# The first matrix of a mixture's expert as stationary operand, copied to a fixed buffer

## The chip, the cores and the metric

The kernel runs on one core of a Trainium2 chip, in one launch. The metric is device time in microseconds (us). All data are fp32. A core has five engines with queues of their own: TensorE (PE, with its weight loads shown apart as PEld), VectorE (DVE), ScalarE (ACT), GpSimd (POOL) and SyncE (SP), which here issues plain DMAs. They meet only at semaphores.

## What is computed

Two transformer layers run over 8 x 256 tokens of width 256. The change touches only the last step, a mixture of 8 experts of which each token uses two:

```
h = relu(einsum('btc,ech->bteh', x, W1) + b1)          # W1: 8 x 256 x 1024
expert_out = einsum('bteh,ehc->btec', h, W2) + b2      # W2: 8 x 1024 x 256
topk_scores, topk_idx = top_k(gate_scores, 2)
top_probs = softmax(topk_scores)
out = sum(take(expert_out, topk_idx) * top_probs)      # then + x and layernorm
```

The kernel computes only the two chosen experts of each token.

## The kernel before

`expert_mixture` first scores all 2048 tokens on the gate, gives each token two slots in an array of 39 tiles of 128 rows (sorted by expert, padded so that a tile has one expert), and scatters the rows there by indirect DMA (`x_slots`). Meanwhile the DMA queues load both matrices of all eight experts into SBUF (`x_w`: w1 and w2). The table `te` holds the expert of each tile; every engine that needs it reads it from SBUF into a register with `value_load` and indexes w1, w2 or a bias with that register.

The tile loop then runs 39 times (`TILES`), with these parts on TensorE, in program order of turn i:

- **up(i)**, L1852: the tile's 128 tokens, already transposed (`xtT`, 2 chunks of 128 channels), are the stationary operand, and 512 columns of w1 stream past them. Two halves of two chunks give 4 calls. The result stands as tokens x 1024 hidden values in PSUM banks 0 and 1.
- **rows(i+1)**, L1835: 2 transposes of the next tile's rows; ScalarE copies them to `xtT` (L1892).
- **down(i-1)**, L1863: 8 calls, each with a 128-wide chunk of the previous tile's `hT` stationary and 256 columns of w2 streaming, into bank 4 or 5.
- **turn(i)**, L1870: since down needs the hidden values transposed, VectorE copies both halves of up(i) to SBUF (`raw`, L1998), and 8 transposes bring them to banks 2 and 3. From there ScalarE applies bias and relu in 8 operations (L1907) and writes `hT`.

VectorE also adds the second bias to each finished down (L2005, tile `y`), and SyncE stores `y` to DRAM. After tile 38, GpSimd gathers each token's two rows back, and VectorE combines and normalizes them. An fp32 call shows as two matmul records, each with a weight load, and a transpose shows as one. Below, up, rows, down and turn mean these parts, and "w(i)" the new copy of tile i's w1.

Of the kernel before, what the change touches and what calls it, by code (L numbers as in the profile page):

```python
# [14 lines left out]
fp32 = mybir.dt.float32  # L15
# [4 lines left out]
ALU = mybir.AluOpType  # L20
# [3 lines left out]
P = 128  # L24
B, T, D = 8, 256, 256
N_STATE = 64
DC = D // P
# [1657 lines left out]
def expert_mixture(nc, ctx, io, x3, xs, ys, out, ident):  # L1685
# [7 lines left out]
    FT = F // P  # L1693
    GRP, NG = 4, NTB // 4
    TILES = xs.shape[0] // P
    HALF = F // 2
    KH = FT // 2
    XR = 4
    GR = 8
# [3 lines left out]

    sg = Signals(nc, ctx, "x")
    acc = sb("x_acc", [P, NTB, D])
    xTr = sb("x_Tr", [P, 2, DC, GRP * P])
    w1, w2 = sb("x_w1", [P, E, DC, F]), sb("x_w2", [P, E, FT, D])
    xt, xtT = sb("x_xt", [P, XR, D]), sb("x_xtT", [P, 2, DC, P])
    raw = sb("x_raw", [P, 2, HALF])
    hT = sb("x_hT", [P, 2, FT, P])  # L1710
    y = sb("x_y", [P, 2, D])
    pair = sb("x_pair", [P, GR, 2, D])
    wg, bg = sb("x_wg", [P, DC, E]), sb("x_bg", [P, E])
    b1r, b1c = sb("x_b1r", [E * FT, P]), sb("x_b1c", [P, E * FT])
    b2b = sb("x_b2b", [P, E, D])
# [14 lines left out]
    with nc.Block() as block:  # L1730
# [61 lines left out]
        @block.tensor  # L1792
        def _(pe):
            mm, tr = nc.tensor.matmul, nc.tensor.transpose

            def group_t(g):
                pe.wait_ge(sg(f"x_in{g}"), 16)
                if g >= 2:
                    for c in range(DC):
                        pe.wait_ge(sg(f"xT{c}"), g - 1)  # L1800
                for c in range(DC):
                    for k in range(GRP):
                        last = tr(ps[g % 2 * 2 + c][:, k * P:(k + 1) * P], acc[:, g * GRP + k, c * P:(c + 1) * P],
                                  ident[:, :])
                    last.then_inc(sg("xT_full"), 1)

            def scores(g):
                for c in range(DC):
                    pe.wait_ge(sg(f"xT{c}"), g + 1)
                for k in range(GRP):  # L1810
                    tb = g * GRP + k
                    for c in range(DC):
                        last = mm(ps[4][:, tb * E:(tb + 1) * E], xTr[:, g % 2, c, k * P:(k + 1) * P], wg[:, c, :],
                                  start=c == 0, stop=c == DC - 1)
                last.then_inc(sg("scores_full"), 1)

            group_t(0)
            pe.wait_ge(sg("small"), 48)
            tr(ps[6][:, 0:E * FT], b1r[:, :], ident[0:E * FT, 0:E * FT]).then_inc(sg("b1_full"), 1)
            for g in range(NG):  # L1820
                if g + 1 < NG:
                    group_t(g + 1)
                scores(g)
            pe.wait_ge(sg("constants"), 4)
            pe.wait_ge(sg("both"), 1)
            flat = both[:, :, :].rearrange("p t e -> p (t e)")
            mm(ps[5][:, 0:NTB * E], before[:, :], flat, start=True, stop=True)
            mm(ps[5][:, NTB * E:2 * NTB * E], ones[:, :], flat, start=True, stop=True).then_inc(sg("counts_full"), 1)

            def rows_t(i):  # L1830
                pe.wait_ge(sg(f"xt_in{i % XR}"), 16 * (i // XR + 1))
                if i >= 2:
                    pe.wait_ge(sg("xtT"), i - 1)
                for c in range(DC):
                    last = tr(ps[6 + i % 2][:, c * P:(c + 1) * P], xt[:, i % XR, c * P:(c + 1) * P], ident[:, :])  # L1835
                last.then_inc(sg("xt_full"), 1)

            pe.wait_ge(sg("b1"), 1)
            rows_t(0)
            pe.wait_ge(sg("te"), 1)  # L1840
            pe.wait_ge(sg("w_in"), 16 * (2 * E + 1))
            expert = None
            for i in range(TILES + 1):
                last_expert = expert
                if i < TILES:
                    expert = pe.value_load(te[0:1, i:i + 1], min_val=0, max_val=E - 1)
                    pe.wait_ge(sg("xtT"), i + 1)
                    if i:
                        pe.wait_ge(sg("raw"), 2 * i)
                    for h in range(2):  # L1850
                        for c in range(DC):
                            last = mm(ps[h][:, :], xtT[:, i % 2, c, :],  # L1852
                                      w1[:, bass.ds(expert, 1), c, h * HALF:(h + 1) * HALF],
                                      start=c == 0, stop=c == DC - 1)
                        last.then_inc(sg("up_full"), 1)
                if i + 1 < TILES:
                    rows_t(i + 1)
                if i:
                    pe.wait_ge(sg("hT"), FT * i)
                    if i >= 3:  # L1860
                        pe.wait_ge(sg("y"), i - 2)
                    for f in range(FT):
                        last = mm(ps[4 + (i - 1) % 2][:, 0:D], hT[:, (i - 1) % 2, f, :],  # L1863
                                  w2[:, bass.ds(last_expert, 1), f, :], start=f == 0, stop=f == FT - 1)
                    last.then_inc(sg("down_full"), 1)
                if i < TILES:
                    for h in range(2):
                        pe.wait_ge(sg("raw"), 2 * i + h + 1)
                        for k in range(KH):
                            last = tr(ps[2 + h][:, k * P:(k + 1) * P], raw[:, h, k * P:(k + 1) * P], ident[:, :])  # L1870
                        last.then_inc(sg("hT_full"), 1)

        @block.scalar
        def _(act):
            sc = nc.scalar
            for g in range(NG):
                if g >= 2:
                    act.wait_ge(sg("scores_full"), g - 1)
                act.wait_ge(sg("xT_full"), DC * g + 1)
                sc.copy(xTr[:, g % 2, 0, :], ps[g % 2 * 2][:, :]).then_inc(sg("xT0"), 1)  # L1880
            act.wait_ge(sg("b1_full"), 1)
            sc.copy(b1c[:, :], ps[6][:, 0:E * FT]).then_inc(sg("b1"), 1)
            act.wait_ge(sg("shifted"), 1)
            sc.activation(pr[:, :, :], lo[:, :, :], ACT.Exp).then_inc(sg("exps"), 1)
            act.wait_ge(sg("two"), 1)
            sc.activation(dd[:, :], m2[:, :], ACT.Exp).then_inc(sg("exps"), 1)

            def rows_in(i):
                act.wait_ge(sg("xt_full"), i + 1)
                if i >= 2:  # L1890
                    act.wait_ge(sg("up_full"), 2 * (i - 1))
                sc.copy(xtT[:, i % 2, :, :], ps[6 + i % 2][:, 0:D].rearrange("p (c t) -> p c t", c=DC))\  # L1892
                    .then_inc(sg("xtT"), 1)

            rows_in(0)
            act.wait_ge(sg("te"), 1)
            act.wait_ge(sg("b1"), 1)
            for i in range(TILES):
                if i + 1 < TILES:
                    rows_in(i + 1)  # L1900
                expert = act.value_load(te[0:1, i:i + 1], min_val=0, max_val=E - 1)
                if i >= 2:
                    act.wait_ge(sg("down_full"), i - 1)
                for f in range(FT):
                    if f % KH == 0:
                        act.wait_ge(sg("hT_full"), 2 * i + f // KH + 1)
                    sc.activation(hT[:, i % 2, f, :], ps[2 + f // KH][:, f % KH * P:(f % KH + 1) * P], ACT.Relu,  # L1907
                                  bias=b1c[:, bass.ds(expert * FT + f, 1)]).then_inc(sg("hT"), 1)

        @block.vector  # L1910
        def _(dve):
# [77 lines left out]
            v.tensor_copy(te[:, :], tef[:, :]).then_inc(sg("te"), 1)  # L1989
            dve.wait_ge(sg("te"), 1)  # L1990
            dve.wait_ge(sg("w_in"), 16 * (2 * E + 1))
            for i in range(TILES + 1):
                if i < TILES:
                    for h in range(2):
                        dve.wait_ge(sg("up_full"), 2 * i + h + 1)
                        if i:
                            dve.wait_ge(sg("hT_full"), 2 * (i - 1) + h + 1)
                        v.tensor_copy(raw[:, h, :], ps[h][:, :]).then_inc(sg("raw"), 1)  # L1998
                if i:
                    j = i - 1  # L2000
                    expert = dve.value_load(te[0:1, j:j + 1], min_val=0, max_val=E - 1)
                    dve.wait_ge(sg("down_full"), i)
                    if j >= 2:
                        dve.wait_ge(sg(f"y_out{j % 2}"), 16 * (j // 2))
                    v.tensor_tensor(y[:, j % 2, :], ps[4 + j % 2][:, 0:D], b2b[:, bass.ds(expert, 1), :]  # L2005
                                    .rearrange("p o d -> p (o d)"), ALU.add).then_inc(sg("y"), 1)
            for tb in range(1, NTB, 2):
                two = (tb - 1, tb)
                for k, share in ((0, m1), (1, dd)):
# [65 lines left out]
```

## Time and profile before

| | |
|---|---|
| median of 3 runs | 1537.91 us (1537.15 to 1542.62) |
| the profiled execution, its time | 1533.47 us |
| its span in the trace | 1531.7 us |
| busy: PE, PEld, DVE, ACT, POOL | 1111.0, 741.1, 735.2, 481.5, 165.7 us |
| tile loop, first up to last down | from 1151.95 to 1468.5 us of the span |

Times in rows are us from the start of the span. "Busy" counts an engine's instructions, and ends of matmuls are modelled, so starts tell more than ends. PEclk is the clock that TensorE was granted, as a share of 2.4 GHz: 1.00 is 2.4 GHz, 0.50 is 1.2 GHz. In a group of instructions, the time in brackets is the engine's idle time before it and what ended that.

### The profile page before, as it was taken

Reading aid. Unit: us, or ns where it says so; the run is one execution under the profiler, and the core shown is the slowest. Engines: PE = TensorE matmul, PEld = TensorE weight load, DVE = VectorE, ACT = ScalarE, POOL = GpSimd, SP = SyncE. Lnnn points to the kernel's source line nnn. Section 1 sums busy time; section 2 is a strip of 40 time slices with the busy share of each in tenths; the row PEclk is TensorE's granted clock in tenths of the full one; section 3 lists DMA queues with packets and bytes.
Section 4 is the critical chain, followed back from the end, with each engine's and each line's share of the span. In section 5 each row is a group of like instructions: output and inputs, shape, how many; then the busy total and the mean of one; then the engine's idle time right before and its main releaser. Section 6 shows DMA issues by size and latency. Waiting matters only on the chain. (4 is left out here: it accounts for less than half of the span.)

```text
span 1531.7 us, 21860 instructions
## 1 busy us (share of the span) xinstructions
PE 1111.0 (73%) x7926; PEld 741.1 (48%) x7926; DVE 735.2 (48%) x1746; ACT 481.5 (31%) x971; POOL 165.7 (11%) x219
## 2 busy tenths in 40 slices
PE   1012597888898979998988996873509999999920
PEld 0011364544565446664556654742505776667720
DVE  7996244566444676448665564243301222222236
ACT  1000132345444434363535542420002323333210
POOL 3781100000000000000000000000070000000043
PEclk9999998788899989699978897975559999999975
DMA  8011102000003000020001200102941101111023
GB/s 252 0 29 29 38 13 69 15 1 14 1 29 100 4 15 1 15 90 28 1 1 42 90 1 14 56 0 87 377 181 35 35 28 35 35 35 35 25 79 96
DMA packets 65479, 77.99 MB, mean 51 GB/s; under 512 B 14960, under 2 KB 57600, under 8 KB 65248
## 3 DMA queue, kind: packets, MB, share of 16 engines
q1 hardware_dynamic: 61040, 63.08, 12.9%
q0 software_dynamic: 4336, 13.50, 2.7%
q8 instruction: 68, 1.11, 0.3%
q14 instruction: 35, 0.29, 0.1%
HBM read 55.86 MB, written 20.71 MB: 50 GB/s over the span
## 5 line engine op out<-in xcount | busy, mean ns | idle before, releaser
L1407 DVE TENSOR_REDUCE mx<-scores_ps 128x4 f32<-128x1024 f32 (+1 forms) x160 | 187.1, 1169 | 137.6 <-PE scores_ps L891 92.6
L1230 ACT ACTIVATE pt<-turned_ps 128x1024 f32<-128x1024 f32 (+1 forms) x160 | 157.9, 987 | 148.6 <-PE turned_ps L913 102.9
L1852 PE MATMUL x_ps<-x_w,x_xtT 128*128 x312 | 142.6, 600 | 0.8 <-ACT x_xtT L1892 0.5
L1863 PE MATMUL x_ps<-x_w,x_hT 128*128 x624 | 141.2, 379 | 2.1 <-ACT x_hT L1907 2.1
L1998 DVE COPY x_raw<-x_ps 128x512 f32<-128x512 f32 x78 | 54.0, 692 | 167.4 <-PE x_ps L1852 167.4
L1907 ACT ACTIVATE x_hT<-x_ps,x_b1c 128x128 f32<-128x128 f32 x312 | 84.9, 383 | 142.2 <-PE x_ps L1870 142.2
L1863 PEld LDWEIGHTS x_ps<-x_w,x_hT 128*128 128x128 f32 x624 | 115.6, 190 | 16.8 <-issue 2.7
L841 POOL COPY vpad<-v 128x64 f32<-128x64 f32 x64 | 16.3, 286 | 738.0 <-PE ps L952 595.0
L903 PE MATMUL turned_ps<-q,k 32*128 32x256 f32 x512 | 73.6, 363 | 24.6 <-DVE mx L1407 13.9
L351 PE MATMUL s_ps<-s_pw,s_cs 64*32 64x64 f32 x512 | 15.8, 310 | 102.1 <-DVEq L298 96.0
L903 PEld LDWEIGHTS turned_ps<-q,k 32*128 32x128 f32 x512 | 45.7, 210 | 84.2 <-issue 49.4
L1852 PEld LDWEIGHTS x_ps<-x_w,x_xtT 128*128 128x128 f32 x312 | 57.0, 193 | 58.6 <-issue 58.6
L952 PE MATMUL ps<-pt,vpad 128*32 128x256 f32 x1024 | 82.1, 446 | 0.8 <-issue 0.8
L2005 DVE TENSOR_TENSOR x_y<-x_ps,x_b2b 128x256 f32<-128x256 f32 x39 | 16.6, 425 | 123.4 <-PE x_ps L1863 123.4
L891 PE MATMUL scores_ps<-k,q 32*128 32x256 f32 x512 | 73.0, 364 | 2.0 <-DVE mx L1407 1.2
L1788 POOL DMA_INDIRECT x_pair<-y_slots,x_slot x32 | 31.7, 991 | 333.4 <-DMA y_slots<-x_y 324.0
L1113 PE MATMUL ps<-wexp,hid 128*128 128x256 f32 x256 | 61.6, 397 | 7.0 <-issue 7.0
L351 PEld LDWEIGHTS s_ps<-s_pw,s_cs 64*32 64x32 f32 x512 | 12.5, 143 | 104.2 <-DVEq L298 52.6
L1101 PE MATMUL ps<-tt_b,wexp 128*128 128x256 f32 x256 | 61.1, 392 | 2.1 <-DVE tt_b L1465 1.4
L913 PE MATMUL turned_ps<-mrow,pick 32*128 32x512 f32 x256 | 58.0, 436 | 0.0
L1113 PEld LDWEIGHTS ps<-wexp,hid 128*128 128x128 f32 x256 | 49.8, 199 | 16.8 <-issue 9.9
L1101 PEld LDWEIGHTS ps<-tt_b,wexp 128*128 128x128 f32 x256 | 48.5, 194 | 12.1 <-issue 3.5
(352 smaller groups left out, 2044.4 us busy)
## 6 DMA issues: line engine op xcount, KB each, us to landing
wexp<-in_L_ffn_w SPq DMA_DIRECT2D x16, 1024.0 KB, 5.4
x_w<-in_L_ffn_W SPq DMA_DIRECT2D x16, 1024.0 KB
x_slots<-s_zero POOLq DMA_DIRECT2D x1, 4992.0 KB, 20.1
x_xt<-x_slots SPq DMA_DIRECT2D x39, 128.0 KB, 2.1
y_slots<-x_y SPq DMA_DIRECT2D x39, 128.0 KB, 1.7
ha<-h SPq DMA_DIRECT2D x16, 256.0 KB, 3.1
h<-s_out SPq DMA_DIRECT2D x32, 64.0 KB, 1.8
x<-hb SPq DMA_DIRECT2D x8, 256.0 KB, 2.5
```

The costliest lines, as they stand in the source:

```text
L891: last = mm(bank[:, qb * T:(qb + 1) * T], q1[r, u.bb, u.tile, qb * P:(qb + 1) * P], k1[r, u.bb, u.tile, :], start=True, stop=True)
L903: mm(bank[:, kt * T:(kt + 1) * T], k1[r, v.bb, v.tile, kt * P:(kt + 1) * P], q1[r, v.bb, v.tile, :], start=kt == 0, stop=False, skip_group ...
L913: mm(bank[:, :].rearrange("p (k n) -> p k n", k=2), which, rows.unsqueeze(1).to_broadcast([32, 2, T]), start=False, stop=True, skip_group_ ...
L952: last = mm(rows[:, 0:T], vpad[:, (pads[w.group] - 1) % 2, kt, w.n, :], data[:, kt * T:(kt + 1) * T], start=kt == 0, stop=kt == 1)
L1101: last = mm(bank[:, (f % 2) * T:(f % 2 + 1) * T], w1[:, c, f * P:(f + 1) * P], mv_[c], start=c == 0, stop=c == DC - 1)
L1113: last = mm(bank[:, 0:D], hid[:, e, f, bb * P:(bb + 1) * P], w2[:, f, :], start=f == 0, stop=f == FT0 - 1)
L1230: sc.activation(pt[v.index // 2 % (PT_RING // 2)][:, :, 0:wide], turned_ps[:, :, 0:wide], ACT.Exp)\
L1407: v.tensor_reduce(mx[:, u.group % 2, 0:blocks, u.n:u.n + 2].rearrange("p b n -> p n b"), scores_ps[:, :, 0:blocks * (P if u.causal else T) ...
L1852: last = mm(ps[h][:, :], xtT[:, i % 2, c, :], w1[:, bass.ds(expert, 1), c, h * HALF:(h + 1) * HALF], start=c == 0, stop=c == DC - 1)
L1863: last = mm(ps[4 + (i - 1) % 2][:, 0:D], hT[:, (i - 1) % 2, f, :], w2[:, bass.ds(last_expert, 1), f, :], start=f == 0, stop=f == FT - 1)
L1907: sc.activation(hT[:, i % 2, f, :], ps[2 + f // KH][:, f % KH * P:(f % KH + 1) * P], ACT.Relu, bias=b1c[:, bass.ds(expert * FT + f, 1)]).t ...
L1998: v.tensor_copy(raw[:, h, :], ps[h][:, :]).then_inc(sg("raw"), 1)
```

## The change

W1 changes its role in up. In turn i, 16 calls (8 chunks f of 128 hidden columns by 2 chunks of channels) each take a 128 x 128 block of w1 as stationary operand, while the tile's 128 tokens stream. The result is hidden x tokens already, so the copy to `raw` and the 8 transposes are gone, and ScalarE reads up's own banks (0, 1 for even tiles, 2, 3 for odd). The blocks are read from a buffer at a fixed address, `w1s`, with two places; VectorE copies the expert's whole w1 (128 x 2048 elements) into it, w(i), for each tile. The buffer, and new places for two others, share memory that is not in use at that time.

```diff
+    w1s = sb("x_w1s", [P, 2, DC, F])
-    raw = sb("x_raw", [P, 2, HALF])
...
                     pe.wait_ge(sg("xtT"), i + 1)
-                    if i:
-                        pe.wait_ge(sg("raw"), 2 * i)
-                    for h in range(2):
+                    pe.wait_ge(sg("w1_now"), i + 1)
+                    if i >= 2:
+                        pe.wait_ge(sg("hT"), FT * (i - 1))
+                    for f in range(FT):
                         for c in range(DC):
-                            last = mm(ps[h][:, :], xtT[:, i % 2, c, :],
-                                      w1[:, bass.ds(expert, 1), c, h * HALF:(h + 1) * HALF],
-                                      start=c == 0, stop=c == DC - 1)
-                        last.then_inc(sg("up_full"), 1)
+                            last = mm(ps[2 * (i % 2) + f // KH][:, f % KH * P:(f % KH + 1) * P],
+                                      w1s[:, i % 2, c, f * P:(f + 1) * P],
+                                      xtT[:, i % 2, c, :], start=c == 0, stop=c == DC - 1)
+                        if f % KH == KH - 1:
+                            last.then_inc(sg("up_full"), 1)
...
-                if i < TILES:
-                    for h in range(2):
-                        pe.wait_ge(sg("raw"), 2 * i + h + 1)
-                        for k in range(KH):
-                            last = tr(ps[2 + h][:, k * P:(k + 1) * P], raw[:, h, k * P:(k + 1) * P], ident[:, :])
-                        last.then_inc(sg("hT_full"), 1)
...
-            for i in range(TILES + 1):
-                if i < TILES:
-                    for h in range(2):
-                        dve.wait_ge(sg("up_full"), 2 * i + h + 1)
-                        if i:
-                            dve.wait_ge(sg("hT_full"), 2 * (i - 1) + h + 1)
-                        v.tensor_copy(raw[:, h, :], ps[h][:, :]).then_inc(sg("raw"), 1)
+            def take_w1(i):
+                expert = dve.value_load(te[0:1, i:i + 1], min_val=0, max_val=E - 1)
+                if i >= 2:
+                    dve.wait_ge(sg("up_full"), 2 * (i - 1))
+                v.tensor_copy(w1s[:, i % 2], w1[:, bass.ds(expert, 1)].rearrange("p o c f -> p (o c) f"))\
+                    .then_inc(sg("w1_now"), 1)
+
+            take_w1(0)
+            for j in range(TILES):
+                if j + 1 < TILES:
+                    take_w1(j + 1)
+                expert = dve.value_load(te[0:1, j:j + 1], min_val=0, max_val=E - 1)
+                dve.wait_ge(sg("down_full"), j + 1)
```

What stands in the queues can be read from the built programs. This is VectorE in the steady tile loop before, from one `y` to the next (a TENSOR_LOAD and the ISA rows behind it are one `value_load` and its address arithmetic):

```order
L2005 TENSOR_TENSOR x_y<-x_ps4,x_b2b 128x256
L1998 COPY x_raw<-x_ps0 128x512 [waits x_hT_full,x_up_full]
L1998 COPY x_raw<-x_ps1 128x512 [waits x_hT_full,x_up_full]
L2001 TENSOR_LOAD x_te
L2001 ISA x2
L2005 ISA [waits x_down_full]
L2005 TENSOR_TENSOR x_y<-x_ps5,x_b2b 128x256
```

The same stretch after the change, from `y` of tile 0 to `y` of tile 1; the copy in it is w(2):

```order
L2004 TENSOR_TENSOR x_y<-x_ps4,x_b2b 128x256
L1990 TENSOR_LOAD x_te
L1990 ISA x2
L1993 ISA [waits x_up_full]
L1993 COPY x_w1s<-x_w1 128x2048
L2000 TENSOR_LOAD x_te
L2000 ISA x2
L2004 ISA [waits x_down_full]
L2004 TENSOR_TENSOR x_y<-x_ps5,x_b2b 128x256
```

The two copies to `raw` have become one copy four times as wide, and it now stands with its own register load between the `y` of one tile and the `y` of the next.

TensorE before, from the last turn of one tile to the first call of down in the next:

```order
L1870 MATMUL x_ps3<-ident,x_raw 128x128 [waits x_raw]
L1870 MATMUL x_ps3<-ident,x_raw 128x128 x3
L1846 TENSOR_LOAD x_te
L1846 ISA x2
L1852 ISA [waits x_raw,x_xtT]
L1852 MATMUL x_ps0<-x_w1,x_xtT 128x512
L1852 ISA
L1852 MATMUL x_ps0<-x_w1,x_xtT 128x512
L1852 ISA
L1852 MATMUL x_ps1<-x_w1,x_xtT 128x512
L1835 MATMUL x_ps6<-ident,x_xt 128x128 [waits x_xtT,x_xt_in2]
L1863 REGISTER_ALU [waits x_hT]
```

And after the change, from the last call of down to the first of the next down:

```order
L1866 MATMUL x_ps4<-x_w2,x_hT 128x256
L1847 TENSOR_LOAD x_te
L1847 ISA x2
L1854 MATMUL x_ps0<-x_xtT,x_w1s 128x128 [waits x_hT,x_w1_now,x_xtT]
L1854 MATMUL x_ps0<-x_xtT,x_w1s 128x128 x7
L1854 MATMUL x_ps1<-x_xtT,x_w1s 128x128 x8
L1836 MATMUL x_ps7<-ident,x_xt 128x128 [waits x_xtT,x_xt_in3]
L1836 MATMUL x_ps7<-ident,x_xt 128x128
L1866 ISA [waits x_hT]
L1866 MATMUL x_ps5<-x_w2,x_hT 128x256
```

The transposes that stood between down and the next up are gone, so up follows down directly, and its first call waits for the copy (`x_w1_now`). This up is that of tile 2 and takes w(2); the down ahead of it is that of tile 0.

## Rows read from the trace of the kernel before

**Rows 1.** The page, a group of instructions: busy us, mean ns, idle before.
```profile
L1998 DVE COPY x_raw<-x_ps 128x512 f32<-128x512 f32 x78 | 54.0, 692 | 167.4 <-PE x_ps L1852 167.4
```

**Rows 2.** A stretch of the loop: PE, PEld, DVE, ACT, POOL busy us; PEclk, DMA.
```profile
1160.00:1200.00 40.00, 40.00 (x172) 27.88 (x171) 9.04 (x15) 12.38 (x45) 0.00 (x0) 1.00 0.09 27
```

**Rows 3.** Chain that ended last, one tile of it: start, us, engine, line.
```profile
1367.21 3.44 PE x_ps L1852 x8
1370.86 3.46 PE x_ps L1863 x16
1374.32 0.87 PE x_ps L1870 x8
1375.19 3.44 PE x_ps L1852 x8
```

**Rows 4.** Timeline of one down and its `y`: start, us, engine, line, count.
```profile
1242.96 3.62 PE L1863 MATMUL x_ps<-x_w,x_hT 128*128 x16
1246.73 0.42 DVE L2005 TENSOR_TENSOR x_y<-x_ps,x_b2b 128x256 f32<-128x256 f32 x1 [3.09 <-PE x_ps L1863]
```

**Rows 5.** VectorE's register load: ns min/median/max, starts; and a copy beside it.
```profile
1242.95 0.69 DVE L1998 COPY x_raw<-x_ps 128x512 f32<-128x512 f32 x1 [1.02 <-PE x_ps L1852]
L2001 DVEq TENSOR_LOAD <-x_te x2: 301/303/305, 1243.0 to 1250.9; - x2
L2001 DVEq SEQ_ASSERT  x2: 23/23/23, 1243.5 to 1251.5; - x2
L2005 DVEq FUSED_REGOPS  x2: 57/57/57, 1246.6 to 1254.6; - x2
```

**Rows 6.** VectorE, SBUF to SBUF, 512 elements, one and two inputs: ns min/median/max.
```profile
L1598 DVE TENSOR_SCALAR g<-g x4: 426/426/429, 513.4 to 1008.1; 128x512 f32<-128x512 f32 x4
L1599 DVE SCALAR_TENSOR_TENSOR g<-g x4: 684/684/685, 513.7 to 1008.4; 128x512 f32<-128x512 f32 x4
```

**Rows 7.** Timeline of weight loads with short streams (64 columns), elsewhere in the program.
```profile
565.85 0.97 PEld L1177 LDWEIGHTS ps<-vg,g 128*128 128x128 f32 x8
565.96 1.00 PE L1177 MATMUL ps<-vg,g 128*128 128x64 f32 x8
```

**Rows 8.** Timeline of a restart of TensorE behind a VectorE operation.
```profile
962.11 0.69 DVE L1465 COPY tt_b<-ps 128x512 f32<-128x512 f32 x1 [1.24 <-PE ps L1008]
963.08 6.77 PEld L1101 LDWEIGHTS ps<-tt_b,wexp 128*128 128x128 f32 x32 [1.25 <-ACT tt_b L1239]
963.11 7.14 PE L1101 MATMUL ps<-tt_b,wexp 128*128 128x256 f32 x32 [1.04 <-DVE tt_b L1465]
```

**Rows 9.** The clock where TensorE has gaps; columns as in rows 2; below, a wait.
```profile
365.00:400.00 35.00, 27.33 (x252) 14.60 (x254) 17.83 (x33) 16.08 (x25) 1.25 (x6) 0.71 0.00 1
391.70:394.90 3.20, 1.49 (x20) 0.93 (x19) 0.86 (x2) 1.96 (x4) 0.00 (x0) 1.00 0.00 0
395.10:398.30 3.20, 3.20 (x30) 1.36 (x22) 0.98 (x3) 0.82 (x2) 0.41 (x2) 0.50 0.00 0
1006.00:1023.00 17.00, 13.72 (x54) 6.57 (x56) 9.08 (x18) 8.10 (x17) 0.00 (x0) 1.00 0.00 0
393.49 0.35 PE L903 MATMUL turned_ps<-q,k 32*128 32x256 f32 x1 [1.71 <-ACT pt L1230]
```

**Rows 10.** Timeline of the loop's start and end on TensorE and VectorE.
```profile
1151.95 5.77 PE L1852 MATMUL x_ps<-x_w,x_xtT 128*128 x8 [0.55 <-ACT x_xtT L1892]
1159.38 3.70 PE L1852 MATMUL x_ps<-x_w,x_xtT 128*128 x8 [0.23 <-issue]
1454.86 3.60 PE L1852 MATMUL x_ps<-x_w,x_xtT 128*128 x8
1468.68 0.42 DVE L2005 TENSOR_TENSOR x_y<-x_ps,x_b2b 128x256 f32<-128x256 f32 x1 [6.20 <-PE x_ps L1863]
```

**Rows 11.** The wait ahead of the loop: `te` written, then the DMA load.
```profile
1107.59 0.17 DVE L1989 CAST x_te<-x_tef 1x39 int32<-1x39 f32 x1
1120.00:1130.00 10.00, 0.00 (x0) 0.00 (x0) 0.00 (x0) 0.00 (x0) 7.56 (x9) 0.50 0.33 120
```

More of the change, by code:

```diff
@@ L1695, in expert_mixture @@
     TILES = xs.shape[0] // P
-    HALF = F // 2
     KH = FT // 2
@@ L1705, in expert_mixture @@
     acc = sb("x_acc", [P, NTB, D])
-    xTr = sb("x_Tr", [P, 2, DC, GRP * P])
+    with ExitStack() as early:
+        xTr = early.enter_context(nc.sbuf_tensor("x_Tr", [P, 2, DC, GRP * P], fp32))
+    with ExitStack() as late:
+        pair = late.enter_context(nc.sbuf_tensor("x_pair", [P, GR, 2, D], fp32))
+    w1s = sb("x_w1s", [P, 2, DC, F])
     w1, w2 = sb("x_w1", [P, E, DC, F]), sb("x_w2", [P, E, FT, D])
     xt, xtT = sb("x_xt", [P, XR, D]), sb("x_xtT", [P, 2, DC, P])
-    raw = sb("x_raw", [P, 2, HALF])
     hT = sb("x_hT", [P, 2, FT, P])
     y = sb("x_y", [P, 2, D])
-    pair = sb("x_pair", [P, GR, 2, D])
     wg, bg = sb("x_wg", [P, DC, E]), sb("x_bg", [P, E])
@@ L1905, in _ @@
                     if f % KH == 0:
-                        act.wait_ge(sg("hT_full"), 2 * i + f // KH + 1)
-                    sc.activation(hT[:, i % 2, f, :], ps[2 + f // KH][:, f % KH * P:(f % KH + 1) * P], ACT.Relu,
+                        act.wait_ge(sg("up_full"), 2 * i + f // KH + 1)
+                    sc.activation(hT[:, i % 2, f, :], ps[2 * (i % 2) + f // KH][:, f % KH * P:(f % KH + 1) * P], ACT.Relu,
                                   bias=b1c[:, bass.ds(expert * FT + f, 1)]).then_inc(sg("hT"), 1)
@@ L1991, in _ @@
             dve.wait_ge(sg("w_in"), 16 * (2 * E + 1))
-            for i in range(TILES + 1):
-                if i < TILES:
-                    for h in range(2):
-                        dve.wait_ge(sg("up_full"), 2 * i + h + 1)
-                        if i:
-                            dve.wait_ge(sg("hT_full"), 2 * (i - 1) + h + 1)
-                        v.tensor_copy(raw[:, h, :], ps[h][:, :]).then_inc(sg("raw"), 1)
[L1999 to L2006, printed above, removed]
+            def take_w1(i):
[10 more added lines that the diff above has]
+                dve.wait_ge(sg("down_full"), j + 1)
+                if j >= 2:
+                    dve.wait_ge(sg(f"y_out{j % 2}"), 16 * (j // 2))
+                v.tensor_tensor(y[:, j % 2, :], ps[4 + j % 2][:, 0:D], b2b[:, bass.ds(expert, 1), :]
+                                .rearrange("p o d -> p (o d)"), ALU.add).then_inc(sg("y"), 1)
             for tb in range(1, NTB, 2):
```

## Prediction

> **What bounds the kernel now.** I read the stretches of the tile loop first. In [rows 2] TensorE is busy for the whole 40 us at granted clock 1.00, and VectorE for 9 of them: TensorE sets the pace, and its work there is the time. The chain of waits says the same [rows 3]. One tile is 3.44 (up) + 3.46 (down) + 0.87 (turn) plus the 0.21 of rows that lies between the first two, and the next up starts 7.98 us after the last (1375.19 - 1367.21). VectorE's copies to `raw` (692 ns, [rows 1]) lie beside down and cost nothing. So a change can gain only by taking TensorE work away, and loses whatever time TensorE now has to wait.
>
> **What goes.** The 8 transposes are 0.87 us of a tile. The two copies to `raw` were hidden. ScalarE's relu (8 operations) stays, only fed earlier: it had the following up as cover, and gets the whole of down and the wait as well.
>
> **What up costs now.** The products are as many: 8 records of 512 columns before, 32 records of 128 columns now. Down streams 256 columns a record, at (3.62 - 0.38) / 15 = 0.216 us from start to start [rows 4], so 128 columns want 0.108. But each record has its own weight load, and there are 32 instead of 8. Where streams were short (64 columns, 0.054), 8 loads took 0.97 us, the last of them 0.19, thus (0.97 - 0.19) / 7 = 0.111 a load, and the matmuls kept that pace (8 in 1.00) [rows 7]. So loads and streams ran side by side, and the load sets the pace. Bounds: 32 x 0.108 = 3.46, and 32 x 0.12 = 3.84 if the two, now nearly equal, get in each other's way. I take 0.1125: 3.60, +0.16 against 3.44.
>
> The Trainium skill has a rule against this (TensorE: Matmul & The Clock Gate, section "Measured speedup vs the span model"): a weight load overlaps a running matmul only when it goes to other row groups of the array. By that rule a 128-row load would queue behind every stream, and up would be about 7 us. The trace disagrees: in [rows 7] load and stream, both over all 128 rows, would by it have taken 0.111 + 0.054 = 0.165 each and took 0.111. It stays as a rival.
>
> **The wait that comes in.** The copy is meant to be a tile ahead; the queues decide. VectorE's order is w(2), y(1), w(3), y(2): behind y(j) comes w(j+2). And y(j) waits for down(j). TensorE's order is up(j+1), rows, down(j), up(j+2), and up(j+2) waits for w(j+2). So the copy can begin only when down(j) is over, and up(j+2) is the very next work of TensorE. Nothing is left to cover the copy; the free second place of `w1s` doesn't help, since the copy is queued behind y. This holds for up(2) to up(38), 37 times. Its price, in the order of the chain:
>
> - from the last matmul start of down to y: 1242.96 + 15 x 0.216 = 1246.20, y starts 1246.73 [rows 4], 0.53; without 0.22 that the matmul itself takes, 0.31.
> - the register load of w. It can run beside y, as the one at 1243.0 ran beside the copy that had started at 1242.95 [rows 5]; it ended at 1243.5 + 0.02, and the address step takes 0.057: 0.65 after the start of y. That is later than y itself (0.42), so 0.65 counts.
> - the copy, 2048 elements. The trace has no such wide copy from SBUF to SBUF on VectorE. Nearest are 512 elements with one input, 426 ns, and with two inputs, 684 ns [rows 6]. If the first runs at twice the rate, 258 ns of it are data and 168 fixed. Then the copy is 4 x 258 + 168 = 1.20 us, and at the slow rate 4 x 516 + 168 = 2.23. It has one input, like the first row: I take 1.20, and keep 2.23 as a rival.
> - the release of TensorE: the copy at 962.11 + 0.69 = 962.80, first weight load 963.08 [rows 8], 0.28; I take 0.25. The first stream follows its load by some 0.15 (32 records spaced 0.216 that end at 970.25 began near 963.2).
>
> The sum is 0.31 + 0.65 + 1.20 + 0.25 + 0.15 = 2.56 us, 2.1 to 2.9 by its small parts.
>
> The Trainium skill says of such copies (VectorE: DVE Perf Modes, section "Mode 2×_2P — use both read ports for one tensor") that fp32 from SBUF to SBUF with one source makes two results a cycle. At its 0.96 GHz that is an estimated 1.07 us of data, near the 1.03 worked out above; no run so far shows this copy.
>
> A tile is then 7.98 - 0.87 + 0.16 + 2.56 = 9.83 us at full clock, +1.85.
>
> **What the wait does to the clock.** So far TensorE never pauses in the loop and has clock 1.00 [rows 2]. Elsewhere it pauses, and the clock suffers: in the 35 us from 365 on, PE is busy for 78% of the time and the mean clock is 0.71; a wait of 1.71 us ends at 393.49, and the next stretch, though full of work, has 0.50 [rows 9]. Against that, 17 us with PE busy for 81% show 1.00 throughout. The new loop works 7.27 of 9.83 us, 74%, in waits of 2.56 us, so I expect drops. A drop at 0.50 over the 3.2 us of the row loses 1.6 us of work; up(0), which starts at half clock, took 5.60 from its start to the next rows against 3.44, 2.2 lost [rows 10] (its record span of 5.77 less the usual overhang of 0.17). Unlike the stretch at 365, the loop then has over 7 us of unbroken work to win the clock back. How often it falls can't be read from here: between never and at each tile. I take every second tile at 1.9: +0.95 a tile.
>
> **The sum.** Ahead of the loop nothing moves: `te` is there at 1107.8 and the big loads are over by about 1120 to 1130, where DMA falls from full to a third [rows 11], so w(0) and w(1) are done long before TensorE starts at 1151.95. Start: up(0) 5.8, rows 0.22, up(1) 3.6, rows 0.22, down(0) 3.45, wait 2.56 put up(2) at 1167.8; before it was 1159.38 + 7.98 = 1167.4 [rows 10]. +0.4. From up(2) to up(38) there are 36 tiles: 36 x 1.85 = +66.6, and 36 x 0.95 = +34.2 for the clock. End: before, 1454.86 to y(38) at 1468.68 is 13.8, in which TensorE waits for the relu; now up 3.6, down(37) 3.45, which covers the relu, and down(38) with its way to y, 3.24 + 0.53, 10.8. -3.0. Together +98.2 against the execution with 1533.47 us, so 1631.7; the median of the runs is 4.4 above it: **1636 us**.
>
> **The rivals.**
>
> *The same wait, and the clock holds.* The 17 us at 1.00 speak for it. Without the 34: 1602. Chance 0.16.
>
> *The clock falls at each tile, or stays down.* At 2.2 a tile, 1681; with the mean of 0.71, the 7.27 us of work take 10.2, and it is 36 x 3.0 instead of 34: 1708. Chance 0.05 for the latter.
>
> *The copy runs at one result a cycle:* +1.03 at 37 waits, 1674. 0.07.
>
> *Loads and streams take turns:* up is 32 x 0.219 = 7.0, +3.4 at 39 tiles, 1602 + 133 = 1735 and up. The skill's rule speaks for it, [rows 7] against it. 0.05.
>
> *Faster: the copy is hidden.* If w(j+2) went ahead while down(j) runs, only the 0.87 less 0.16 would count: 36 x -0.71, and -3.0: 1537.9 - 28.6 = 1509. For that the wait would have to be gone; it decides at 0.71, where wait and saving cancel. y alone, with the way to it, is 0.73 already. Since both queues are in order and the semaphores are explicit, 0.04. Between, no change: 0.01.
>
> **How the numbers follow.** My forecast, with some falls of the clock, has 0.62, and its own range is 1605 to 1680. With the warm case and its small terms at their low ends (1.5 instead of 1.85 a tile: 1589), and the slow copy, the range is 1585 to 1685. Two runs of this kernel differ by up to 0.35%, so 0.5% is about what can be told from no change. Faster 0.04, same 0.01, slower 0.95.
>
> **What would show it.** In the new trace: VectorE's copy of 128x2048, 1.2 us long, starts some 0.65 after each y; the first weight load of up has over 2 us of idle time before it, ended by that copy; tiles 9.8 us apart at full clock and longer where PEclk is 0.5; 32 records of up in about 3.6. Wrong it would be if copies started while down runs, if up's records were 0.2 apart, or if the copy took over 2 us.

## The result and the profile after

| | before | changed |
|---|---|---|
| median | 1540.26 us (4 runs, 1537.15 to 1544.17) | 1623.99 us (4 runs, 1616.22 to 1625.61) |
| profiled execution, span | 1531.7 us | 1623.8 us |
| first to last `y`, in the profile | 301.8 us | 381.2 us |

The changed kernel takes 1.0537 times as long (95% interval 1.0496 to 1.0577). It is slower by 84 us where 98 were forecast, and 1624 lies in the range of 1585 to 1685. (The forecast started from the three runs of before that were known then, median 1537.91; 1540.26 is with a fourth.)

Two groups of the page; [rows 1] has the copy that stood there before:

```profile
L1854 PE MATMUL x_ps<-x_xtT,x_w1s 128*128 128x128 f32 x1248 | 168.9, 300 | 84.7 <-issue 83.6
L1993 DVE COPY x_w1s<-x_w 128x2048 f32 x39 | 47.8, 1227 | 29.4 <-issue 29.4
```

Up now has 85 us of idle time ahead of it, where up in the loop before had next to none (0.8 us at the loop's start). The page puts it down to "issue", since it names no releaser for this wait. The timeline over one tile shows what TensorE waits for (start, us, engine, line; the time in brackets is idle time ahead):

```profile
1246.85 3.62 PE L1866 MATMUL x_ps<-x_w,x_hT 128*128 x16
...
1250.61 0.42 DVE L2004 TENSOR_TENSOR x_y<-x_ps,x_b2b 128x256 f32<-128x256 f32 x1 [9.36 <-PE x_ps L1866]
...
1251.37 1.23 DVE L1993 COPY x_w1s<-x_w 128x2048 f32 x1 [0.34 <-issue]
...
1252.67 3.65 PEld L1854 LDWEIGHTS x_ps<-x_xtT,x_w1s 128*128 128x128 f32 x32 [2.61 <-issue]
1252.70 3.81 PE L1854 MATMUL x_ps<-x_xtT,x_w1s 128*128 128x128 f32 x32 [2.24 <-issue]
...
1256.35 0.38 PE L1836 MATMUL x_ps<-ident,x_xt 128*128 128x128 f32 x2
```

It is the chain of the prediction in its order: down, `y`, copy, up. The copy ends at 1252.60, the first weight load starts at 1252.67. The register load runs between y and the copy; VectorE's own rows show it from 1250.6 to 1251.2:

```profile
L1990 DVEq TENSOR_LOAD <-x_te x2: 302/302/302, 1250.6 to 1260.4; - x2
L1990 DVEq SEQ_ASSERT  x2: 23/23/23, 1251.2 to 1260.9; - x2
```

The chain that ended last, which in [rows 3] was up, down, turn without a gap:

```profile
1252.70 3.81 PE x_ps L1854 x32
1256.73 3.46 PE x_ps L1866 x16
1260.18 2.24 issue
1262.42 3.81 PE x_ps L1854 x32
```

That is a tile of 9.72 us (1262.42 - 1252.70) instead of 7.98. One tile in three is longer. Its up reads, and the stretches at the start of it and behind it (columns as in [rows 2]):

```profile
1241.36 5.44 PE L1854 MATMUL x_ps<-x_xtT,x_w1s 128*128 128x128 f32 x32 [2.25 <-issue]
```

```profile
1241.50:1244.70 3.20, 3.20 (x16) 3.20 (x17) 0.00 (x0) 0.00 (x0) 0.00 (x0) 0.50 0.08 26
1245.00:1272.00 27.00, 20.43 (x135) 18.20 (x133) 4.92 (x6) 7.63 (x27) 0.00 (x0) 1.00 0.08 25
```

The clock is at 0.50 over these 3.2 us and then back at 1.00 for two tiles and more. Up is 5.44 instead of 3.81 us, 1.63 more. From y to y I count 11 such tiles, of 11.3 us each, together 17.6 us over the usual; two more take 10.1, for a reason that wasn't looked for.

The 39 y of the changed kernel and, as measure for later, those of e1_copy_first (ns min/median/max, first and last start in us; the changed kernel first):

```profile
L2004 DVE TENSOR_TENSOR x_y<-x_ps,x_b2b x39: 424/425/426, 1179.0 to 1560.1; 128x256 f32<-128x256 f32 x39
```

```profile
L2005 DVE TENSOR_TENSOR x_y<-x_ps,x_b2b x39: 424/425/426, 1168.1 to 1439.4; 128x256 f32<-128x256 f32 x39
```

From first to last y, the loop grew by 79.4 us against the 301.8 of before, and this is nearly all that the change did. Behind the last y lie 63.0 us before and 63.6 after. The other 12.0 us between the two profiles arose ahead of the first y, almost all where the programs are the same: the first up starts at 1151.95 before and at 1163.98 after. In the profiles below it starts anywhere between 1153 and 1164. So I compare loops, from first to last y, wherever a few microseconds matter.

### The profile page after: what moved, and what is told of

The parts are those of the page before. It is cut to its first block and busy times, and to the rows that moved or that the text cites. A ratio compares the mean times of both kernels' runs of the same rounds, so it can differ in the third digit from the quotient of the medians.

```text
span 1623.8 us, 22994 instructions
## 1 busy us (share of the span) xinstructions
PE 1120.3 (69%) x8550; PEld 815.9 (50%) x8550; DVE 728.9 (45%) x1707; ACT 481.2 (30%) x971; POOL 167.9 (10%) x219
## 5 line engine op out<-in xcount | busy, mean ns | idle before, releaser
L1854 PE MATMUL x_ps<-x_xtT,x_w1s 128*128 128x128 f32 x1248 | 168.9, 300 | 84.7 <-issue 83.6
L1854 PEld LDWEIGHTS x_ps<-x_xtT,x_w1s 128*128 128x128 f32 x1248 | 162.5, 214 | 99.1 <-issue 97.3
L2004 DVE TENSOR_TENSOR x_y<-x_ps,x_b2b 128x256 f32<-128x256 f32 x39 | 16.6, 425 | 348.0 <-PE x_ps L1866 348.0
L1889 ACT COPY x_xtT<-x_ps 128x256 f32<-128x256 f32 x39 | 14.5, 372 | 326.1 <-PE x_ps L1836 326.1
L1993 DVE COPY x_w1s<-x_w 128x2048 f32 x39 | 47.8, 1227 | 29.4 <-issue 29.4
```

Source lines behind the costliest of these rows:

```text
L1854: last = mm(ps[2 * (i % 2) + f // KH][:, f % KH * P:(f % KH + 1) * P], w1s[:, i % 2, c, f * P:(f + 1) * P], xtT[:, i % 2, c, :], start=c = ...
L1993: v.tensor_copy(w1s[:, i % 2], w1[:, bass.ds(expert, 1)].rearrange("p o c f -> p (o c) f"))\
```

## The experiments

All are built from the changed kernel. "Loop" is the time from the first to the last y in the profiled execution, and "usual tile" the distance of two y there at full clock; each profile is of one execution. The ratio is to runs of the kernel before that were taken along with each experiment, with medians of 1544.93 us for the first four experiments and 1542.01 for e6 and e7.

| | median, us | ratio to before (95%) | usual tile, us | loop, us |
|---|---|---|---|---|
| before | 1540.26 | | 7.98 | 301.8 |
| changed | 1623.99 | 1.054 (1.050 to 1.058) | 9.72 | 381.2 |
| e1_copy_first | 1515.04 | 0.981 (0.976 to 0.986) | 7.25 | 271.3 |
| e2_half_copy | 1582.40 | 1.027 (1.021 to 1.033) | 9.19 | 345.6 |
| e3_filler | 1598.94 | 1.037 (1.032 to 1.043) | 9.70 | 363.0 |
| e5_no_copy | 1511.70 | 0.980 (0.975 to 0.984) | 7.25 | 271.3 |
| e6_register_early | 1589.07 | 1.029 (1.023 to 1.035) | 9.29 | 347.3 |
| e7_copy_twice | 1507.06 | 0.976 (0.972 to 0.980) | 7.25 | 271.3 |

### The copy ahead of y

```diff
             take_w1(0)
+            take_w1(1)
             for j in range(TILES):
-                if j + 1 < TILES:
-                    take_w1(j + 1)
+                if j + 2 < TILES:
+                    take_w1(j + 2)
```

> The changed kernel with one move on VectorE: w(j+2) now stands ahead of y(j) instead of behind it, so it can run while down(j-1) or up(j+1) still runs; nothing else differs and both buffer places still suffice. My theory (the copy is exposed only because it is queued behind y): TensorE never waits in the loop, a tile takes 3.6 + 0.2 + 3.45 = 7.25 us instead of 9.72, the granted clock stays at 1.00, and 37 tiles give back some 107 us of the changed kernel: 1512 to 1520, below the kernel before. Rival 1 (up itself is dearer, loads and streams getting in each other's way once there is no wait between tiles): up 3.8 to 4.2 and 1525 to 1540. Rival 2 (the wide copy beside running matmuls slows them or is slowed itself): tiles of 7.5 or more and a copy well over 1.23 us. Rival 3 (the wait isn't the copy's): the time stays near 1624.

The loop's stretch from 1180 to 1440, and the timeline of a tile:

```profile
1180.00:1440.00 260.00, 259.26 (x1776) 243.76 (x1774) 57.44 (x71) 90.90 (x322) 0.00 (x0) 1.00 0.12 36
```

```profile
1240.04 3.76 PEld L1854 LDWEIGHTS x_ps<-x_xtT,x_w1s 128*128 128x128 f32 x32
1240.25 3.73 PE L1854 MATMUL x_ps<-x_xtT,x_w1s 128*128 128x128 f32 x32
...
1240.56 0.42 DVE L2005 TENSOR_TENSOR x_y<-x_ps,x_b2b 128x256 f32<-128x256 f32 x1 [5.25 <-PE x_ps L1866]
...
1241.32 1.23 DVE L1993 COPY x_w1s<-x_w 128x2048 f32 x1 [0.34 <-issue]
...
1243.82 0.38 PE L1836 MATMUL x_ps<-ident,x_xt 128*128 128x128 f32 x2
```

TensorE is busy for 259.26 of the 260 us and its clock stays at 1.00. The row of the copy is the same as before the move, 0.76 us behind a y and 1.23 long, only it is now the copy for one tile later, so TensorE already has its blocks and runs on beside it. 109.9 us of loop are gained by the place of one call (37 waits of 2.47 make 91.4, the long tiles 17.6 and 0.7), with the same two buffer places, and the kernel is about 2% faster than the one before (0.976 to 0.986 of its time). The theory holds; rival 1 falls with up at 3.57 (1243.82 - 1240.25), rivals 2 and 3 as well.

### Half the copy, in the place of the change

```diff
-                v.tensor_copy(w1s[:, i % 2], w1[:, bass.ds(expert, 1)].rearrange("p o c f -> p (o c) f"))\
-                    .then_inc(sg("w1_now"), 1)
+                n = F if i < 2 else F // 2
+                v.tensor_copy(w1s[:, i % 2, :, 0:n], w1[:, bass.ds(expert, 1), :, 0:n]
+                              .rearrange("p o c f -> p (o c) f")).then_inc(sg("w1_now"), 1)
```

> The changed kernel in its own order, but from tile 2 on the copy takes only half of the hidden columns (1024 elements instead of 2048); the other half of the stationary blocks is that of tiles 0 and 1, so this computes something else and only the time counts. My theory: the copy takes 0.69 instead of 1.23 us, the wait at up shrinks by the same 0.54, and 37 of them are 20 us: 1604; if the clock then falls less often, up to 20 us more is gained, down to 1585. Rival (TensorE waits for something other than the copy, such as the register load or y): 1618 to 1624.

The copy's group from 1160 on, and the stretch from 1180 to 1440:

```profile
L1994 DVE COPY x_w1s<-x_w 128x1024 f32 x37 | 25.7, 694 | 13.3 <-issue 13.3
```

```profile
1180.00:1440.00 260.00, 211.54 (x1406) 191.00 (x1405) 31.32 (x56) 71.21 (x252) 0.00 (x0) 0.99 0.10 29
```

The copy is shorter by 0.53 us (1227 - 694 ns) and so is the tile (9.72 - 9.19): every nanosecond of the copy is on the path. The loop is 35.6 us shorter: 37 x 0.53 = 19.6, and the other 16 are almost all the clock's, since one tile (of 11.2) is long instead of 11. The median of 1582 is 3 us below the lower figure that I gave, well within what the stages ahead of the loop vary by.

### Work for TensorE in the wait

```diff
+                    if i >= 2:
+                        for _ in range(4):
+                            mm(ps[6 + i % 2][:, D:2 * D], ident[:, :], w2[:, 0, 0, :], start=True, stop=True)
                     pe.wait_ge(sg("w1_now"), i + 1)
```

> The changed kernel in its own order with 4 extra matmuls of 256 columns (1.7 us at full clock, results unused) put on TensorE ahead of each up's wait for the copy, from tile 2 on. They lie in the wait of 2.5 us, so the chain over VectorE is as long as it was. My theory of the clock term (every third tile has its up at half clock because of the waits): the granted clock stays 1.00 through the loop, tiles are 9.7 us apart without exception, and 12 x 1.6 = 19 us are gained: 1600 to 1606. Rival (the clock falls at such intervals whatever TensorE does in the wait, or the filler delays up): 1620 to 1640.

The stretch, and the timeline from the filler to up:

```profile
1180.00:1440.00 260.00, 246.76 (x1550) 220.77 (x1549) 44.59 (x54) 67.63 (x240) 0.00 (x0) 1.00 0.09 28
```

```profile
1240.47 1.89 PE L1851 MATMUL x_ps<-x_w,ident 128*128 128x256 f32 x8
...
1241.54 1.23 DVE L1996 COPY x_w1s<-x_w 128x2048 f32 x1 [0.33 <-issue]
...
1242.82 3.84 PE L1857 MATMUL x_ps<-x_xtT,x_w1s 128*128 128x128 f32 x32 [0.46 <-DVE x_w1s L1996]
```

Up still waits for the copy, now by name, and the tile stays at 9.70. But there is no long tile left: the loop is 18.2 us shorter than that of the change, where 11 long tiles had cost 17.6. Adding 148 useless matmuls saved what the falls of the clock had cost. The theory holds, and the clock's part of the loss is measured by itself. (The median is 1 us below the range that I gave.)

### No copy

```diff
-                    pe.wait_ge(sg("w1_now"), i + 1)
+                    pe.wait_ge(sg("w1_now"), min(i + 1, 2))
...
             take_w1(0)
+            take_w1(1)
             for j in range(TILES):
-                if j + 1 < TILES:
-                    take_w1(j + 1)
```

> The changed kernel with the copy done for tiles 0 and 1 only; from tile 2 on up reads whatever stands in the two places and waits for nothing from VectorE. It computes something else; only the time counts. It is the loop with the new up and without any copy: 7.25 us a tile and 1510 to 1518. My theory: e1_copy_first takes the same time within 4 us, since a hidden copy costs nothing. Rival (a copy beside the matmuls costs TensorE something): this one is faster than e1_copy_first by more than 4 us.

```profile
L2003 DVE TENSOR_TENSOR x_y<-x_ps,x_b2b x39: 424/425/426, 1172.1 to 1443.4; 128x256 f32<-128x256 f32 x39
```

The loop takes 271.3 us, as that of e1_copy_first, and both have tiles of 7.25. By the medians the difference is 3.3 us, which is within the intervals of both. A copy in the right place costs nothing that shows.

### The register load ahead of y

```diff
-            def take_w1(i):
-                expert = dve.value_load(te[0:1, i:i + 1], min_val=0, max_val=E - 1)
+            def load_reg(i):
+                return dve.value_load(te[0:1, i:i + 1], min_val=0, max_val=E - 1)
+
+            def take_w1(i, expert):
...
-            take_w1(0)
+            take_w1(0, load_reg(0))
+            following = load_reg(1)
             for j in range(TILES):
                 if j + 1 < TILES:
-                    take_w1(j + 1)
+                    take_w1(j + 1, following)
+                if j + 2 < TILES:
+                    following = load_reg(j + 2)
```

> The changed kernel in its own order of work, but the register load for w(j+2) stands ahead of y(j) on VectorE, where it has over 7 us of idle time; only its address step and the copy itself stay behind y(j). In the changed kernel the copy starts 0.76 us after y. My theory (the register load, not y, sets that distance): the copy now starts 0.45 to 0.5 after y, tiles at full clock are 9.72 - 0.28 = 9.44 apart, 37 x 0.28 = 10 us are gained, and the clock may fall more or less often: 1605 to 1615. Rival (y's 0.42 us and the semaphores set the distance, the load runs beside it): tiles stay at 9.72, 1620 to 1626.

The timeline around a wait, and the stretch from 1180 to 1440:

```profile
1243.09 0.42 DVE L2009 TENSOR_TENSOR x_y<-x_ps,x_b2b 128x256 f32<-128x256 f32 x1 [7.74 <-PE x_ps L1866]
1243.43 1.22 DVE L1995 COPY x_w1s<-x_w 128x2048 f32 x1
...
1244.72 3.65 PEld L1854 LDWEIGHTS x_ps<-x_xtT,x_w1s 128*128 128x128 f32 x32 [2.18 <-issue]
1244.75 3.81 PE L1854 MATMUL x_ps<-x_xtT,x_w1s 128*128 128x128 f32 x32 [1.81 <-issue]
```

```profile
1180.00:1440.00 260.00, 209.12 (x1399) 188.58 (x1398) 43.70 (x56) 71.39 (x252) 0.00 (x0) 1.00 0.10 29
```

The copy starts 0.34 after y, even before y's record ends, instead of 0.76. So the register load did set the distance, and by 0.42 rather than the 0.28 that I expected. Tiles are at 9.29, and none is long: 37 x 0.43 = 15.9 us for the load and 17.6 for the clock make 33.5 of the 33.9 us by which the loop is shorter. With TensorE's waits at 2.24 us the clock fell at every third tile, at 1.81 never, each in the one execution that was profiled. But e2_half_copy, with shorter waits (1.71 us), had one fall, so what decides whether the clock falls stays open; shown is only that the falls went from 11 to one or none. My range of 1605 to 1615 left the second gain out.

### Twice the copy, in the covered place

```diff
-                v.tensor_copy(w1s[:, i % 2], w1[:, bass.ds(expert, 1)].rearrange("p o c f -> p (o c) f"))\
-                    .then_inc(sg("w1_now"), 1)
+                for k in range(2):
+                    v.tensor_copy(w1s[:, i % 2], w1[:, bass.ds(expert, 1)].rearrange("p o c f -> p (o c) f"))\
+                        .then_inc(sg("w1_part" if k == 0 else "w1_now"), 1)
+                    if k == 0:
+                        dve.wait_ge(sg("w1_part"), i + 1)
```

> e1_copy_first (w(j+2) ahead of y(j)) with each copy done twice, one behind the other. Theory: in this place the copy has a tile's 7.25 us as cover, so the second 1.25 us costs nothing, and the time is that of e1_copy_first within 4 us (1511 to 1519), where the same 1.25 us in the changed kernel's own order would be 46 us. Rival (the copy is only half hidden there, or takes SBUF access from the matmuls): over 1525, and tiles over 7.25.

```profile
1243.33 3.73 PE L1854 MATMUL x_ps<-x_xtT,x_w1s 128*128 128x128 f32 x32
...
1244.42 2.49 DVE L1994 COPY x_w1s<-x_w 128x2048 f32 x2 [0.35 <-issue]
...
1246.90 0.38 PE L1836 MATMUL x_ps<-ident,x_xt 128*128 128x128 f32 x2
```

In this timeline the doubled copy, 2.49 us, lies beside an up of 3.57 and costs nothing: tiles of 7.25, loop 271.3, as without. (The median, 1507, is 4 us below what I expected at least and no better than e1_copy_first by the loop.) In the exposed place half a copy was worth 20 us; here a whole one more is worth none.

## Why the prediction was right

**Order decides, not the buffers.** The reading of the two queues, w(j+2) behind y(j), y(j) behind down(j), up(j+2) right behind down(j), gave the sign and is shown by e1_copy_first: one call moved, with the same two places, and the loop went from 381.2 to 271.3.

**The wait.** Forecast 2.56 us, measured 2.47 (9.72 - 7.25). Its parts: way to y 0.31, measured 0.30 (last matmul start 1246.85 + 15 x 0.216 = 1250.09, y at 1250.61, less 0.22); register load 0.65, measured 0.76; copy 1.20, measured 1.23; release 0.25, measured 0.07; first stream 0.15, measured 0.11 (what is left of the 2.47; 0.03 of it is from load to first stream, and behind a wait up itself takes 0.08 longer, 3.65 to the next rows instead of 3.57). The rows show only 2.24 as idle, since the modelled end of down's last matmul lies some 0.16 late and up's 0.08 are no idle time. The release was sized too high from a restart with other work ahead of it, the register load too low, and they nearly cancel.

**The copy's rate.** 1227 ns for 2048 elements and 694 for 1024 give 0.52 ns an element and 161 ns fixed, close to the 0.50 and 168 worked out from [rows 6]. The trace agrees with the two results a cycle that the Trainium skill gives for such a copy (VectorE: DVE Perf Modes, section "Mode 2×_2P — use both read ports for one tensor").

**Up.** Forecast 3.60, measured 3.57 without a wait ahead, or 0.112 us a record. Weight loads over all 128 rows, 32 of them in 3.76 us, lay beside streams of 128 columns. The rule of the Trainium skill that a load overlaps only a matmul on other row groups (TensorE: Matmul & The Clock Gate, section "The mechanism", not the section that the prediction names) would have it at 7; here the measurement decides against it. The same section lets a load run ahead also when it goes to a background buffer for weights; whether that happened here no run shows. The change as such, less turn and plus 0.13 for up, was worth 0.73 us a tile, which the queue order hid.

**The clock.** This is the term that was mis-sized: "every second tile at 1.9", 34 us, was every third tile or so at 1.6, 17.6 us in all, and e3_filler got 18.2 back by keeping TensorE busy. That it falls at all, with TensorE busy for 75% of the time, was read rightly from [rows 9]; how often could not be had from the profile of before.

**Start and end.** The end was forecast at -3.0 and is -3.0: up(38) starts at 1549.29 and the last y at 1560.15, 10.9 instead of 13.8. The start is the rest: 36 x 1.74 = 62.6, 17.6 for the clock, 0.7 for two odd tiles and -3.0 make 77.9 of 79.4, so the start took 1.5 where 0.4 was forecast: up(0) took 6.39 us to the next rows instead of 5.8, for most of it at half clock, and up(1) then waited 0.54 us for its own rows, which the forecast had left out. The forecast of 98.2 was thus too high by 16.6 for the clock and 36 x 0.11 = 4 for the tile, and too low by about 2 in small terms. So the loop was forecast some 19 us too long. That the profiled execution, with 1625.6 us, came within 6 of the 1631.7 forecast for it is luck: 12.0 us that no term stands for arose ahead of the loop.

What stays open: why the stages ahead of the loop take up to 12 us more in one execution than in another, and what makes the clock fall at one wait and not at the next. Neither was tried.

## What to carry to other kernels

"A tile ahead" is a property of the queues, not of a buffer: write down, for the engine that prefetches, what stands in front of the prefetch and what that waits for, and for the consumer, what stands between the work that it waits for and the wait. If the prefetch is behind an operation on the consumer's latest result, it is not ahead at all, whatever the number of buffers (this follows from the order; no run here had a third place). Regular waits on TensorE can cost twice, once by themselves and once by the clock: at 2.24 us in 9.72 the second part was 17.6 us, and even useless matmuls won it back.

## What the hardware showed that I had not expected

- A loop in which TensorE idled for 2.24 us in every 9.72 us lost the full clock at every third tile or so (11 times in 37 waits), in a steady pattern; with 1.81 in 9.29 it never did, and with 1.71 in 9.19 once, so the length of the wait doesn't order them. Each count is of one execution.
- The copy, a VectorE operation with its register ready (e6_register_early), started 0.34 us after the start of a 0.42 us operation ahead of it; a register load between them made that 0.76.
- The stages ahead of the loop, the same in every kernel here, ended at times spread over 12 us (first up at 1152 to 1164), more than several of the effects that were to be told apart.
